# First attention of an eight-core hybrid layer: three weight matrices loaded as four-byte tiles and converted by VectorE and ScalarE, with orders of loads, of the last gate and of the first tile's transposes moved

**Trace summary.** One profiled execution on the slowest core, in us unless ns is written; L12 is line 12 of the kernel. 1 busy time (PEld: TensorE's weight loads), 2 busy tenths in 40 slices (PEclk: granted clock), 3 DMA queues, 4 the chain that ended last, 5 costly groups with the idle time before them and its releaser, 6 DMA issues.

```text
span 1904.7 us, 31381 instructions; the slowest of 8 cores (1881.8 to 1904.7 us)
## 1 busy us (share of the span) xinstructions
PE 1629.9 (86%) x11044; PEld 935.2 (49%) x11044; DVE 1196.3 (63%) x2119; ACT 1006.4 (53%) x1360; POOL 218.7 (11%) x222
## 2 busy tenths in 40 slices
PE   2488846666589999999997988888978999999998
PEld 2365524444244444444445656666644444444444
DVE  3377638666667676776753554555566767767673
ACT  3487736657255555455545655555535544555543
POOL 1000000000112121111200111111111211112110
PEclk9799978778699999999998999999989999999999
DMA  9987346445407501011012011111320011010100
GB/s 172 255 272 242 121 137 199 155 143 205 151 10 140 118 23 45 25 43 45 23 36 89 35 59 65 68 67 68 112 78 23 23 45 36 33 45 23 45 16 30
DMA packets 59145, 167.53 MB, mean 88 GB/s; under 512 B 5984, under 2 KB 6240, under 8 KB 58992
## 3 DMA queue, kind: packets, MB, share of 16 engines
q1 hardware_dynamic: 50384, 148.22, 23.2%
q0 software_dynamic: 8608, 17.30, 5.8%
HBM read 149.25 MB, written 33.55 MB: 96 GB/s over the span
## 4 chain that ended last, share of the span: by engine, by line
PE 65%; DMA 12%; DVE 10%; issue 6%; ACT 4%; SPq 2%; POOL 1%; DVEq 0%; ACTq 0%; POOLq 0%
PE pb L657 23%; PE pb L644 22%; DMA r_hbm<-xt 4%; PE pb L711 3%; DMA w<-w_t 2%; DMA warena<-wv_t 2%; DMA xt<-r_hbm 2%; PE pbf L752 2%; PE pb L633 2%; PE pbf L633 1%; PE pb L752 1%; PE pbf L770 1%; PE pb L546 1%; PE pb L770 1%; PE pb L736 1%
## 5 line engine op out<-in xcount | busy, mean ns | idle before, releaser
L644 PE MATMUL pb<-w,xqT 128*128 128x512 fp8e4 x2048 | 471.9, 382 | 2.9 <-ACT xqT L1036 2.9
L657 PE MATMUL pb<-w,hqT 128*128 128x512 fp8e4 x2048 | 452.0, 379 | 0.0
L657 PEld LDWEIGHTS pb<-w,hqT 128*128 128x128 bf16 x2048 | 199.1, 98 | 234.3
L644 PEld LDWEIGHTS pb<-w,xqT 128*128 128x128 bf16 x2048 | 196.6, 99 | 219.7 <-issue 10.1
L1051 ACT ACTIVATE hbuf<-hbuf 128x1024 f32<-128x1024 f32 x128 | 134.6, 1052 | 155.4 <-DVE hbuf L1462 151.4
L1045 ACT ACTIVATE hqT<-pb,cst 128x1024 bf16<-128x1024 f16 x64 | 71.3, 1114 | 176.5 <-PE pb L633 176.5
L1056 ACT ACTIVATE sqjunk<-hbuf 128x1024 bf16<-128x1024 f32 x128 | 135.0, 1054 | 9.1 <-ACT hbuf L1051 0.4
L1462 DVE SCALAR_TENSOR_TENSOR hbuf<-pb,fx,b1r 128x512 f32<-128x512 f32 x128 | 94.2, 747 | 69.2 <-PE pb L644 66.5
L1462 DVE SCALAR_TENSOR_TENSOR hbuf<-pb,warena 128x512 f32<-128x512 f32 x128 | 94.2, 747 | 69.1 <-PE pb L644 66.3
L711 PE MATMUL pb<-xnT,warena 128*128 128x256 bf16 x1024 | 127.3, 287 | 4.8 <-ACT kT L1111 4.4
L506 PE MATMUL pb<-xr,warena 128*128 128x256 bf16 x512 | 70.0, 297 | 53.9 <-DVE xr L1265 25.9
(11 more groups left out here) (241 smaller groups left out, 2523.1 us busy)
## 6 DMA issues: line engine op xcount, KB each, us to landing
w<-w_t SPq DMA_DIRECT2D x32, 1024.0 KB, 16.2
xt<-r_hbm SPq DMA_DIRECT2D x57, 512.0 KB, 4.1
r_hbm<-xt SPq DMA_DIRECT2D x37, 512.0 KB, 2.7
w<-w_t SPq DMA_DIRECT2D x34, 512.0 KB, 6.6
stage<-w_t SPq DMA_DIRECT2D x22, 512.0 KB, 7.2
y<-xt SPq DMA_DIRECT2D x16, 512.0 KB, 2.9
xt<-x SPq DMA_DIRECT2D x12, 512.0 KB, 4.8
warena<-w_t SPq DMA_DIRECT2D x8, 512.0 KB, 6.8
```

The lines of the kernel that those rows point to most:

```text
L644: m = e.matmul(pb[cb % 4][:], xqT[:, 128 * ic:128 * ic + 128], W8[:, 4096 * cb + 512 * ic:4096 * cb + 512 * ic + 512], start=(ic == 0), st ...
L657: m = e.matmul(pb[4 + oh][:], hqT[:, 128 * hc:128 * hc + 128], W8[:, o:o + 512], start=(hc == 0), stop=(hc == 31))
```

**Starting point.**

- time, median of 3 runs: 1949.67 us (1897.28 to 2023.58)
- profiled execution: its own time: 1905.75 us
- profiled execution: span of the slowest core: 1904.7 us
- spans of the 8 cores: 1881.8 to 1904.7 us
- mean granted TensorE clock of the cores: 0.936 to 0.945 of full speed
- TensorE matmul busy: 1629.9 us (86%)
- VectorE / ScalarE / GpSimd busy: 1196.3 us (63%) / 1006.4 us (53%) / 218.7 us (11%)
- DMA issue to landing of the four attention matrices: 21.9 us the first, 72.8 us the last
- 0 to 48 us: matmul busy, DMA share, bytes moved: 12.50 us, 0.99, 172 GB/s
- 48 to 96 us: the same: 22.11 us, 1.02, 256 GB/s
- one ScalarE pass over 128x1024 four-byte elements (line 1051): 1.05 us

**Computes.**

```python
# attention A, on xn = layernorm(x)
x_prev = pad(xn, one row at the top)[:-1]
k = (xn * mix_k + x_prev * (1 - mix_k)) @ Wk.T
v = (xn * mix_v + x_prev * (1 - mix_v)) @ Wv.T
r = sigmoid((xn * mix_r + x_prev * (1 - mix_r)) @ Wr.T)
# wkv: a scan over time with a decay for each head: num = sa + exp(u+k)*v, den = sb + sum exp(u+k)
x = x + (r * wkv(k, v)) @ Wo.T

# feed-forward: w1 (4096x1024) and w2 (1024x4096) are made ternary in the kernel
def bitlinear(x, w, b):
    xq = activation_quant(rmsnorm(x))         # 127 / row maximum
    wq = clip(round(w / mean(abs(w))), -1, 1) # ternary
    return xq @ wq.T + b
x = x + bitlinear(gelu(bitlinear(layernorm(x), w1, b1)), w2, b2)
```

**Change tried.** The matrices k, v and r are no longer loaded by converting DMAs of GpSimd. SyncE loads them as 24 four-byte chunks of 128x1024 into `W32`, with 14 chunk buffers; VectorE converts the even chunks into `warena`, and ScalarE the odd ones. The output matrix is still loaded by a converting DMA of GpSimd, which now waits until the first matrix has landed. Tiles 2 and 3 of x are loaded behind chunk 15, and the first whole loads of w1 wait for the conversions of the chunks in their buffers. In groups up to 3 the half loads stand at the end of SyncE's group, behind the stores and the x loads. In group 7 ScalarE quantizes and evacuates the first feed-forward tile ahead of its last `quant` calls, and VectorE does its last ternary piece of that group behind the last gate. In both feed-forward parts the transposes of the first tile stand at hidden blocks 4 to 7 in place of 1, 2, 4 and 5.

```diff
@@ -113,7 +113,7 @@
-        "d_wk", "d_wv", "d_wr", "d_wo", "d_bw",
+        "d_wo", "d_bw", "v_cw", "a_cw", "d_wc0", "d_wc1", "d_wc2", "d_wc3", "d_wc4", "d_wc5", "d_wc6", "d_wc7", "d_wc8", "d_wc9", "d_wc10", "d_wc11", "d_wc12", "d_wc13",
@@ -166,7 +166,7 @@
-    AW = (("wk_t", "d_wk"), ("wv_t", "d_wv"), ("wr_t", "d_wr"), ("wao_t", "d_wo"))
+    AW = ("wk_t", "wv_t", "wr_t", "wao_t")
     BW = ("wq_t", "wkb_t", "wvb_t", "wbo_t")
@@ -188,6 +188,14 @@
         return xs(k) if k < 4 else W32[:, 14336 + 1024 * (k - 4):15360 + 1024 * (k - 4)]
...
+    def chunk32(k):
+        return W32[:, 1024 * (k % 14):1024 * (k % 14) + 1024]
...
+    def cast_chunk(k):
+        return W[:, 1024 * k:1024 * k + 1024]
@@ -248,6 +256,9 @@
             e.wait_ge(S["a_wq"], i - 6)
+        elif i < 5:
+            e.wait_ge(S["v_cw"], 8 + i)
+            e.wait_ge(S["a_cw"], 8 + i)
         src, a = whole(i)
@@ -273,9 +284,14 @@
             e.dma_start(out=o, in_=dr[i]).then_inc(S["d_in"], 16)
-        for t in (2, 3):
-            e.dma_start(out=xa(t), in_=xv_[:, t, :]).then_inc(S["d_x%d" % t], 16)
-        e.wait_ge(S["d_wv"], 16)
+        for k in range(24):
+            if k >= 14:
+                e.wait_ge(S["v_cw" if k % 2 == 0 else "a_cw"], (k - 14) // 2 + 1)
+            e.dma_start(out=chunk32(k), in_=dr[AW[k // 8]][128 * (k % 8):128 * (k % 8) + 128, :]).then_inc(
+                S["d_wc%d" % (k % 14)], 16)
+            if k == 15:
+                for t in (2, 3):
+                    e.dma_start(out=xa(t), in_=xv_[:, t, :]).then_inc(S["d_x%d" % t], 16)
         for i in range(4):
@@ -286,7 +302,7 @@
                 load_whole(e, i)
-            for i in halves[0:8]:
+            for i in halves[0:8] if gg > 3 else ():
                 load_half(e, i)
@@ -311,7 +327,7 @@
                 load_whole(e, i)
-            for i in halves[8:]:
+            for i in halves[8:] if gg > 3 else halves:
                 load_half(e, i)
@@ -399,9 +415,6 @@
     def gpsimd_program(e):
-        for wi, (nm, sem) in enumerate(AW):
-            e.dma_start(out=W[:, 8192 * wi:8192 * wi + 8192].rearrange("p (a o) -> p a o", o=C),
-                        in_=dr[nm].rearrange("(a p) o -> p a o", p=128)).then_inc(S[sem], 16)
         attn_a_gpsimd(e)
@@ -417,6 +430,9 @@
         root(1)
+        e.wait_ge(S["d_wc7"], 16)
+        e.dma_start(out=W[:, 24576:32768].rearrange("p (a o) -> p a o", o=C),
+                    in_=dr["wao_t"].rearrange("(a p) o -> p a o", p=128)).then_inc(S["d_wo"], 16)
         for gg in range(8):
@@ -550,7 +566,8 @@
         x_transposes(1)
-        e.wait_ge(S["d_wk"], 16)
+        e.wait_ge(S["v_cw"], 4)
+        e.wait_ge(S["a_cw"], 4)
         for gg in range(8):
@@ -565,7 +582,8 @@
             if gg == 0:
-                e.wait_ge(S["d_wv"], 16)
+                e.wait_ge(S["v_cw"], 8)
+                e.wait_ge(S["a_cw"], 8)
             e.wait_ge(S["v_mv"], gg + 1)
@@ -575,7 +593,8 @@
             if gg == 0:
-                e.wait_ge(S["d_wr"], 16)
+                e.wait_ge(S["v_cw"], 12)
+                e.wait_ge(S["a_cw"], 12)
             e.wait_ge(S["v_mr"], gg + 1)
@@ -664,8 +683,9 @@
             for cb in range(8):
-                if not first and cb in (1, 2, 4, 5):
-                    h_transposes(n - 1, (1, 2, 4, 5).index(cb))
+                places = (4, 5, 6, 7) if n % 16 == 1 else (1, 2, 4, 5)
+                if not first and cb in places:
+                    h_transposes(n - 1, places.index(cb))
                 if not last:
@@ -983,18 +1003,33 @@
         e.activation(decr[:, 1:2], decr[:, 1:2], Act.Exp).then_inc(S["a_dec"], 1)
+        def cast(k):
+            e.wait_ge(S["d_wc%d" % (k % 14)], 16 * (k // 14 + 1))
+            e.activation(cast_chunk(k), chunk32(k), Act.Identity, bias=0.0, scale=1.0).then_inc(S["a_cw"], 1)
...
         norm(0)
...
         x_evac(1)
+        for k in (1, 3, 5):
+            cast(k)
         product(0, 0, "a_pk", "p_k")
+        cast(7)
         product(0, 1, "a_pv", "p_v")
+        for k in range(9, 16, 2):
+            cast(k)
         for gg in range(8):
...
             exp_k(gg, 1)
+            if gg == 0:
+                cast(17)
+                cast(19)
             product(gg, 2, "a_pr", "p_r")
...
             exp_k(gg, 3)
+            if gg == 0:
+                cast(21)
+                cast(23)
             quant(gg, 0)
@@ -1016,10 +1051,11 @@
             tanh_r(gg, 3)
+            if gg == 7:
+                x_quant(e, 0)
+                xq_evac(e, 0)
             quant(gg, 7)
         quant(8, 0)
-        x_quant(e, 0)
-        xq_evac(e, 0)
@@ -1341,8 +1377,17 @@
             norm_shift(t)
+        def cast(k):
+            e.wait_ge(S["d_wc%d" % (k % 14)], 16 * (k // 14 + 1))
+            e.tensor_copy(out=cast_chunk(k), in_=chunk32(k)).then_inc(S["v_cw"], 1)
...
+        for k in (0, 2, 4):
+            cast(k)
         difference(0)
+        cast(6)
         mix(0, g["xk"], "a_pk", "v_mk")
+        for k in range(8, 16, 2):
+            cast(k)
         e.wait_ge(S["a_dec"], 1)
@@ -1351,6 +1396,9 @@
             mix(gg, g["xv"], "a_pv", "v_mv")
+            if gg == 0:
+                for k in range(16, 24, 2):
+                    cast(k)
             if gg < 7:
@@ -1392,10 +1440,12 @@
             gate(gg, 2)
-            ternary(gg, 7)
+            if gg < 7:
+                ternary(gg, 7)
         x_scale(e, 0, step, after)
...
         gate(7, 3)
+        ternary(7, 7)
         for spot in range(4):
```

**After the run.** The kernel now needs 1.6% less time.

The changed kernel takes 1869.37 us (median of 4 runs; the fastest 1868.27) against 1897.28 us for the fastest run of the kernel before. In some executions of either kernel the cores of one die run at a lower granted clock and the time is several per cent longer; the ratio leaves these out (the median of 1949.67 us in the table of before is such a time) and compares 1897.28 and 1900.86 us before with 1868.27, 1869.01 and 1869.72 us now. The ratio is 0.9842, with a 95% interval of 0.9813 to 0.9870: 30 us of about 1899, less than 2%. The forecast was 1864 us in a range of 1838 to 1905, and a gain of 37 us.

The account below looks back on a forecast made before the run. Bounds: the weight load at the front, one input-tile wait mid first attention, and each feed-forward part's start. Gains 21 + 6 + 8 + 2 = 37 us from about 1901 give 1864 us, range 1838 to 1905.

Parts of the forecast that it names:

- The middle: First attention, before the fifth group: half loads ahead of stores and input loads; 21 of VectorE's 23.1 us wait gained.
- The front: Load of weights at the start: constants land sooner, first projection about 10 us earlier, 6 us of it counted.
- strongest way to end slower: First group: fourth matrix delays second and third, w1 tiles leave later; 30 us more than all gains lost; slower 0.05.
- The feed-forward parts: Start of each feed-forward part: three hidden blocks fill TensorE's 5.1 us wait for first hidden transposes; 8 us for both.
- Last gate and first tile: Last gate and the first tile's transposes, moved by the change: 2 us gained.

**Why the prediction was close in time and where its terms were off.**

The kernel took 1869 us where 1864 was forecast, and gained 30 us where 37 were forecast. The main cause of the measured gain of 30 us is one order in SyncE's queue. In the fourth group of attention A eight half loads of feed-forward weights stood ahead of the residual stores and of the input loads for the fifth group. With only that order changed, the kernel took 0.9877 of the time before (0.9861 to 0.9892), 23.4 us less; with the whole change except that order, 0.9965 (0.9953 to 0.9978), 6.7 us less. The two sum to the whole. What failed in the forecast is the size of two terms: 6 us at the front, where under 1 us came, and 8 us for the two feed-forward parts, where 5.0 us came. The total was as close as it was partly by luck, since the middle term came out 2.4 us above its forecast and covered part of that.

**The middle, forecast 21 us: right.** The forecast read a wait of 23.1 us of VectorE for input tiles and took all but 2 us as gained. In the traces the stretch from the fourth to the fifth group became 24.8 us shorter, median of the cores, and with the order alone the time fell by 23.4 us. The mechanism had two parts, which the forecast did not weigh against each other: a kernel with one of the eight half loads left ahead shortened that stretch by 10.7 us and not by 24.8, and gained 9.1 us. Somewhat more than half of the stall stayed with the one half load that waits for ScalarE's last pass, and the rest was the issues and bytes of the other seven. The forecast allowed 2 us for half loads that now come behind the stores; in the changed kernel they go out at 231.7 us, nearly when they did before (230.1), since the pass sets that, and ScalarE waits 4.0 us for them.

**The front, forecast 6 us: its size was wrong.** The forecast let the first projection start 10 us earlier, because the small constants no longer land behind the converting loads, and kept 6 us of it. The first step held: constants 15 us sooner, and the first projection started at 27.1 us in place of 38.5 us on the same core. The step that failed was to keep 6 us of that. With everything but the half loads' order changed the kernel gained 6.7 us where the last gate, the first tile's quantization and the first tiles' transposes alone gave 5.9, so under 1 us is left for the route (1.0 us with an interval of about -1.2 to 3.2 when those two kernels' runs are compared directly). The traces say the same: the second group's denominators came about 2 us earlier than in the one trace of the kernel before, at 113.1 us, but three more kernels with the old route had them at 113.5 to 114.1 us. The forecast said itself that the bytes ahead of the w1 tiles (w1 is the first feed-forward matrix, whose tiles ScalarE sums on the way) stay the same, and that fits what the traces show: a projection that starts early in a stretch where a later tile gates the group only waits longer. ScalarE before (core 3; start, length, idle time before it), the pass over the fifth w1 tile and the tanh behind it, which TensorE needs to go on:

```profile
88.72 1.91 ACT L917 ACTIVATE w<-w 128x2048 f32<-128x2048 f32 x1 [4.40 <-DMA w<-w_t]
90.53 0.19 ACT L917 ACTIVATION_READ_ACCUMULATOR w<-w 128x1 f32 x1
90.62 0.58 ACT L975 ACTIVATE th<-pb 128x512 bf16<-128x512 f32 x1
```

and in the changed kernel:

```profile
87.42 1.91 ACT L937 ACTIVATE w<-w 128x2048 f32<-128x2048 f32 x1 [3.59 <-DMA w<-w_t]
89.24 0.19 ACT L937 ACTIVATION_READ_ACCUMULATOR w<-w 128x1 f32 x1
89.33 0.58 ACT L995 ACTIVATE th<-pb 128x512 bf16<-128x512 f32 x1
```

The tile ends ScalarE's wait 1.3 us earlier, which is no more than cores and traces of the same front differ (the pass starts at a median of 86.7 to 88.3 us in the four kernels with the old route, at 86.4 and 86.7 us in the two with the new one). The DMA engines were busy 0.95 or more of every 10 us from 10 to 110 us in both kernels. Doing every conversion twice moved the second group by 1.3 us in one trace, so the conversions' own work is not the reason (the forecast priced each at 1.05 us; they took 1.06 us on ScalarE and 0.69 us on VectorE). When the output matrix's 4.2 MB were held back behind that tile, the tile came 7.6 us sooner, which speaks for the bytes; but that kernel held up GpSimd's roots as well and ended later, so the bytes are shown to move the tile and not shown to shorten the kernel.

The forecast's strongest way to end slower was that the output matrix, now loaded beside the second and third, delays them and costs 30 us. The delay happened: the first product with the third matrix started at 69.9 us against 57.2 us (59.3 us with the output matrix held back), and the first group's denominators came 20.2 us later. The cost did not follow, because the second group's were back at the time of before; they stand behind the fifth w1 tile, which came no later. Whether the kernel would end sooner without that delay is not shown. The page "DMA: Bandwidth & Descriptors" of the Trainium skill, section "Queues, rings and completion order", says that each DMA engine goes round robin between the queues it has work for. The runs fit that without showing the turns: with the output matrix out of the way, the chunks of the third matrix took a median of 19.5 us from issue to landing, and 27.9 us with it beside them.

**The feed-forward parts, forecast 8 us: the mechanism was right, the size was not.** The forecast filled TensorE's wait of 5.1 us with three hidden blocks and took 4 us for each part. In the changed kernel they gave 2.6 and 2.4 us by the traces. The step that failed is the overlap. The wait for the transposes is gone, but the hidden blocks take four banks of PSUM (TensorE's output memory) in turn, so the fifth block needs the bank of the first, which VectorE must empty, and VectorE was still making the hidden tile that the transposes read. TensorE now stands 2.2 us for that eviction. The chain of the changed kernel there (start, length):

```profile
503.80 2.75 DVE hq L1545 x4
506.71 0.76 DVE hbuf L1512
507.60 3.08 PE pb L663 x8
```

VectorE (`DVE`) makes the hidden tile until 506.6 us, empties the bank, and the block starts on TensorE (`PE`).

**Last gate and first tile, forecast 2 us: right.** The first feed-forward transposes came 4.2 us nearer, 1.5 us were given back before the first hidden block, so 2.7 us stayed. These two moves were run only together with the feed-forward transposes (5.9 us for all), so their share is read from traces.

**What is open.** Attention B, whose code is the same in all kernels, took 402.0 us from its start to the first hidden block in the traced execution of the kernel before, and 404.2 to 406.9 us in those of the seven other kernels. The cores of one execution differ by more: 397.8 to 405.8 us in that of before. That hides 2 to 5 us of the gain in any comparison of single traces, and no run here says why. The sum of the parts by stretch (24.8 + 2.1 + 2.7 + 2.6 + 2.4 = 34.6 us) is above the 30 us measured; the 2.4 us of attention B are the largest known piece between them, and 2.1 us of the sum are the front's, of which the other traces leave 1 us or less.

**What to carry to other kernels.**

When one engine issues all transfers in program order, look for an issue that waits on slow compute and ask what stands behind it: an urgent load that is ready goes first, and a load that is only needed later goes last, however little it weighs. An earlier start is worth little if a later arrival gates the same stretch; where the DMA engines are busy all along, look first at the bytes ahead of that last arrival, and only then at the route by which they come. A wait that is to be filled with other work is worth what is left after that work's own needs, here the PSUM banks which the same engine has to empty.

**What the runs showed that I had not expected.**

The order of loads mattered as much by what waits as by what moves: with one half load of 0.5 MB ahead of the stores in place of eight (4.2 MB), more than half of the stall stayed (14.1 of 24.8 us). The page "DMA: Bandwidth & Descriptors" of the Trainium skill says in "Anatomy of one DMA — SWDGE (gpsimd) path" that a DMA's semaphore wait is done by the issuing sequencer before dispatch. The traces agree on GpSimd, where two roots behind a waiting load ran only at 80.9 us, after the load had gone out at 79.8, and they show the same on SyncE: before 230.1 us nothing that stood behind the waiting half load left the queue, though the store went out at 206.4 us where no half load stood ahead of it.

The bytes that the profile counts for a converting DMA are the written, two-byte ones: a matrix of 1024x1024, which is 4 MB in its four-byte form, stands there as 2048 KB. The kernel before shows 161, 152, 211 and 166 GB/s in the first four stretches of 10 us, with the DMA engines busy 0.78 to 1.08; the changed one shows 141, 303, 340 and 250 GB/s in the same stretches at 0.59 to 1.06. Both deliver the fifth w1 tile within 1.3 us of each other, so the larger number is not a faster front.

The granted clock of TensorE fell to 0.50 of full speed, the 1.2 GHz level, in the changed kernel from 40 to 50 us, where TensorE was busy 3.46 of 10 us, after 4.04 busy us at a mean of 0.85 in the ten before, and was at 1.00 from 20 to 30 us after a mostly idle start (2.02 of 20 us busy).
